# A mixture's last combining stage: one weighted sum of three terms, on VectorE and ScalarE before, as products with diagonal matrices on TensorE after

## The chip, the cores and the metric

The kernel runs on one NeuronCore of a Trainium2 chip. The metric is device time in microseconds for one execution, the median of several runs. Profiles come from one execution each, recorded by the hardware profiler. Engines are called TensorE (PE; its weight loads are PEld), VectorE (DVE), ScalarE (ACT), GpSimd (POOL) and SyncE (SP, which here only issues transfers).

## The reference

Four layers work on x, 2 x 2048 rows of 256 numbers: linear attention, a feed-forward block, causal attention, and the feed-forward block again. The change concerns the end of the last one. A layer norm gives xn; a dense branch and two chosen experts of eight work on it, and a gate mixes them:

```python
abel_out = gelu(xn @ abel_w + abel_b)
topw = softmax(top2(xn @ moe_gate_w + moe_gate_b))
moe_out  = topw[0] * expert_0(xn) + topw[1] * expert_1(xn)     # then three fixed rotations
gate  = sigmoid(concat(abel_out, moe_out) @ gc_w + gc_b)
mixed = abel_out * (1 - gate) + moe_out * gate
return residual + mixed
```

The rotations are folded into the experts' weights. So for each row the output is residual + a0 y0 + a1 y1 + s d, where y0 and y1 are the two experts' results, d is the dense row, a0 and a1 are the gate times the experts' weights, and s is one minus the gate.

## The kernel before

The 4096 rows are 32 tiles of 128 rows (one row to a partition), in NG = 8 groups of GT = 4 tiles. `mixture(r)` is the feed-forward block; r = 1 is the last layer. It normalises, routes rows to experts through DRAM, runs 71 slots of 128 rows through the experts (TensorE's products, lines 1436 to 1476), scatters their results to DRAM by an indirect transfer (line 1224), and then combines.

This last stage is the only one that the change touches. Each engine has its program written out by hand; semaphores order them. Arrays: `xs` holds the residual rows, `ab` the dense rows, `res` is a ring of RING = 4 buffers, each with a group's two results per row; column C of a result row carries its share of the gate's sum. `bank` is PSUM, eight banks of 512 numbers to a partition, which this stage does not use.

- SyncE, line 1278, loads a group's results into a ring buffer (1 MB each). From group 4 on it waits until `x2` says that the group four earlier is finished. After the eighth load it issues the eight stores of `xs` to the output (line 1283), each when its group is finished.
- VectorE, per group g: the gate's argument z in four small operations (lines 1161 to 1171), a wait for ScalarE's exponential of it (line 1341), then 1 + e (line 1175), its reciprocal (1178), and the factors `gw2` = a0, a1 (1182) and `shut` = s (1183).
- ScalarE, for each tile: `copy` (line 170), a1 y1 in place in `res`, and after the next group's exponential s d in place in `ab`; each is a 128x256 copy with a factor for each partition.
- VectorE, one group later, `results`: a0 y0 + a1 y1 (line 1137, one for each tile); two groups later, `dense_part`: `xs` + s d (line 1145, two tiles at once) and `whole`: `xs` + the sum of the results (line 1154, two tiles at once), which counts `x2`.

VectorE interleaves these with the small operations of the group at hand, so that each small one's result is ready when the next asks for it. TensorE has no work in the stage.

Of the kernel before, what the change touches and what calls it, by code (L numbers as in the profile page):

```python
# [19 lines left out]
P = 128  # L20
# [5 lines left out]
def build(nc, d, out):  # L26
# [6 lines left out]
    T = B * N  # L33
# [5 lines left out]
    NG = NT // GT  # L39
# [9 lines left out]
    with ctx:  # L49
# [805 lines left out]
        def mixture(r):  # L855
# [16 lines left out]
            done = rt.take(E, dt=I32)  # L872
            ntile, tincl, ends = rt.take(E), rt.take(E), rt.take(E)
            cmpn, cmpt, weight = rt.take(E, NT), rt.take(SLOTS, E - 1), rt.take(SLOTS, E - 1)
            tf, row, used = rt.take(SLOTS), rt.take(SLOTS), rt.take(SLOTS)
            z, gate, shut = ([rt.take(GT) for _ in range(2)] for _ in range(3))
            zz, gw2 = ([rt.take(GT, 2) for _ in range(2)] for _ in range(2))
# [15 lines left out]
            if r == 0:  # L893
# [19 lines left out]
            z_ok, ez_ok, gate_ok, y2_ok, xab_ok, y1_ok, x2_ok, o_st = (  # L913
                s("z"), s("ez"), s("gate"), s("y2"), s("xab"), s("y1"), s("x2"), s("stored"))
            sab_ok = s("shut_dense")
# [21 lines left out]
            with nc.Block() as block:  # L937
                @block.vector
                def _(v):
# [192 lines left out]
                    def results(g, t):  # L1132

                        if 0 <= g < NG:
                            q, i = res[g % RING], g * GT + t
                            v.wait_ge(y2_ok, i + 1)
                            v.scalar_tensor_tensor(q[:, t, 0, 0:C], q[:, t, 0, 0:C], gw2[g % 2][:, t, 0:1], q[:, t, 1, 0:C],  # L1137
                                                   ALU.mult, ALU.add).then_inc(y1_ok, 1)

                    def dense_part(g, h):  # L1140

                        if g >= 0:
                            v.wait_ge(sab_ok, GT * g + HALF * (h + 1))
                            i = slice(g * GT + h * HALF, g * GT + (h + 1) * HALF)
                            v.tensor_tensor(xs[:, i, :], xs[:, i, :], ab[:, i, :], ALU.add).then_inc(xab_ok, 1)  # L1145

                    def whole(g, h):

                        if g >= 0:
                            v.wait_ge(xab_ok, 2 * g + h + 1)  # L1150
                            v.wait_ge(y1_ok, GT * g + HALF * (h + 1))
                            i = slice(g * GT + h * HALF, g * GT + (h + 1) * HALF)
                            o = xs[:, i, :]
                            v.tensor_tensor(o, o, res[g % RING][:, h * HALF:(h + 1) * HALF, 0, 0:C], ALU.add).then_inc(x2_ok, 1)  # L1154

                    for g in range(NG + 2) if r == 1 else ():
                        u = g % 2
                        if g < NG:
# [3 lines left out]
                            small(v.tensor_reduce(z[u], zz[u], AX.X, ALU.add))  # L1162
                            dense_part(g - 2, 0)
                            results(g - 1, 0)
                            v.wait_ge(dve, n)
                            small(v.scalar_tensor_tensor(z[u], z[u], gcb[:], zab[:, tiles(g)], ALU.add, ALU.add))
                            dense_part(g - 2, 1)
                            results(g - 1, 1)
                            v.wait_ge(dve, n)

                            v.tensor_scalar(z[u], z[u], -87.0, None, ALU.max).then_inc(z_ok, 1)
                            results(g - 1, 2)
                            results(g - 1, 3)
                            v.wait_ge(ez_ok, g + 1)
                            small(v.tensor_scalar(gate[u], z[u], 1.0, None, ALU.add))
                            whole(g - 2, 0)
                            v.wait_ge(dve, n)
                            small(v.reciprocal(gate[u], gate[u]))
                            whole(g - 2, 1)
                            v.wait_ge(dve, n)  # L1180
                            after(v, sab_ok, GT * (g - 1))
                            v.tensor_tensor(gw2[u], wts[:, tiles(g), :], cols(gate[u], 2), ALU.mult).then_inc(gate_ok, 1)
                            v.tensor_tensor(shut[u], z[u], gate[u], ALU.mult).then_inc(gate_ok, 1)
                            v.wait_ge(gate_ok, 2 * (g + 1))
                        else:
                            for h in range(2):
                                dense_part(g - 2, h)
                            for t in range(GT):
                                results(g - 1, t)
                            for h in range(2):  # L1190
                                whole(g - 2, h)
# [36 lines left out]
                def _(sp):  # L1228
# [47 lines left out]
                    for g in range(NG) if r == 1 else ():  # L1276
                        after(sp, x2_ok, 2 * (g - RING + 1))
                        sp.dma_start(res[g % RING].rearrange("p t k c -> p t (k c)"), y[:, tiles(g), :]).then_inc(y_ld[g % RING], 16)
# [8 lines left out]
                def _(act):  # L1287
# [45 lines left out]
                    for g in range(NG + 1) if r == 1 else ():  # L1333
                        h = g - 1
                        if g >= 1:
                            act.wait_ge(gate_ok, 2 * (h + 1))
                            for t in range(GT):
                                copy(act, res[h % RING][:, t, 1, 0:C], res[h % RING][:, t, 1, 0:C], gw2[h % 2][:, t, 1:2]).then_inc(y2_ok, 1)
                        if g < NG:
                            act.wait_ge(z_ok, g + 1)  # L1340
                            act.activation(z[g % 2], z[g % 2], ACT.Exp, scale=-1.0).then_inc(ez_ok, 1)
                        if g >= 1:
                            for t in range(GT):
# [680 lines left out]
```

## Time and profile before

| | us |
|---|---|
| median of 3 runs | 1424.03 (1423.05 to 1424.71) |
| the profiled execution, its own time | 1424.87 |
| its span, first to last instruction | 1423.2 |
| TensorE busy in the span | 1152.3 (81%) |
| VectorE busy | 811.7 (57%) |
| ScalarE busy | 548.4 (39%) |
| GpSimd busy | 412.7 (29%) |
| mean granted TensorE clock | 0.897 of 2.4 GHz |

The profile's busy times are sums over the whole span; they say nothing of a single stage. For one stage its stretch, its timeline by engine and the chain of work that ended last are read. The granted clock is 1.00 (2.4 GHz) or 0.50 (1.2 GHz) at any moment, and a figure between is a mean over a stretch. A timeline's row may hold several like instructions (x4); its length then runs from the start of the first to the end of the last, and pipelined ones overlap.

### The profile page before, as it was taken

How to read it: one execution, taken by the hardware profiler on the slowest of the kernel's cores; microseconds unless marked ns; L12 is line 12 of the kernel's file. 1: busy time of each engine (PE TensorE's matmuls, PEld its weight loads, DVE VectorE, ACT ScalarE, POOL GpSimd, SP SyncE). 2: the span in 40 equal slices, each digit the busy share in tenths (PEclk: the TensorE clock that was granted, in tenths of full speed). 3: DMA queues.
4: the chain of work that ended last, by engine and by line, in shares of the span. 5: the costliest groups of instructions: out<-in, count | busy, mean ns of one | idle time of the engine just before them, and what ended most of it. 6: DMA issues, size and time to landing. Idle time of an engine off the chain costs nothing. (4 is left out here: it accounts for less than half of the span.)

```text
span 1423.2 us, 25600 instructions
## 1 busy us (share of the span) xinstructions
PE 1152.3 (81%) x7238; PEld 999.7 (70%) x7239; DVE 811.7 (57%) x2637; ACT 548.4 (39%) x1093; POOL 412.7 (29%) x478
## 2 busy tenths in 40 slices
PE   5796996982799999963799989997970999999930
PEld 5664674871688888862689878896860888888830
DVE  6435664886344554435776667545773445445448
ACT  1111562441355455541233333332440445554545
POOL 3001110477344444420000000001676344444410
PEclk9897997696799999996899999998885999999975
DMA  8400242258542332224011101000476753333347
GB/s 289 144 0 0 90 164 103 84 210 257 181 148 86 100 89 86 85 81 162 1 45 46 45 3 44 1 0 1 167 247 194 273 184 101 103 100 104 102 170 237
DMA packets 75430, 161.09 MB, mean 113 GB/s; under 512 B 11270, under 2 KB 36562, under 8 KB 75354
## 3 DMA queue, kind: packets, MB, share of 16 engines
q1 hardware_dynamic: 54794, 104.93, 21.5%
q0 software_dynamic: 19776, 54.45, 12.3%
q8 instruction: 37, 0.61, 0.2%
q10 hardware_dynamic: 784, 0.79, 0.2%
q14 instruction: 39, 0.32, 0.1%
HBM read 88.66 MB, written 71.47 MB: 113 GB/s over the span
## 5 line engine op out<-in xcount | busy, mean ns | idle before, releaser
L1436 PE MATMUL bank<-ew,rows 128*128 x852 | 307.8, 361 | 4.4 <-DVE rows L1083 2.7
L1438 PE MATMUL bank<-ew,rows 128*128 x852 | 272.5, 320 | 0.0
L1437 PE MATMUL bank<-low_in,rows 128*128 x852 | 272.3, 320 | 0.0
L1224 POOL DMA_INDIRECT results<-xh x142 | 141.6, 997 | 311.2 <-DVE xh L1103 296.5
L1436 PEld LDWEIGHTS bank<-ew,rows 128*128 128x128 f32 x852 | 162.8, 191 | 17.0 <-issue 10.7
L1438 PEld LDWEIGHTS bank<-ew,rows 128*128 128x128 f32 x852 | 160.7, 189 | 11.7
L1083 DVE SCALAR_TENSOR_TENSOR rows<-bank,rows 128x256 fp32r<-128x256 f32 x142 | 60.3, 424 | 188.7 <-ACT rows L175 188.7
L1437 PEld LDWEIGHTS bank<-low_in,rows 128*128 128x128 f32 x852 | 162.2, 190 | 6.8
L606 POOL TENSOR_TENSOR work<-work,mhalf 128x8 f32<-128x8 f32 (+1 forms) x20 | 37.9, 1894 | 402.9 <-DVE work L599 402.9
L1112 DVE TENSOR_TENSOR rows<-bank,rows 128x512 fp32r<-128x512 f32 x142 | 98.2, 691 | 97.9 <-ACT rows L170 97.9
L1321 ACT ACTIVATE xh<-bank 128x512 f32<-128x512 f32 x142 | 84.9, 598 | 150.6 <-PE bank L1438 149.3
L1205 POOL DMA_INDIRECT slots_in<-xh,work x128 | 127.1, 993 | 49.3 <-issue 35.9
L170 ACT ACTIVATE xh<-bank 128x256 f32<-128x256 f32 (+1 forms) x181 | 76.7, 430 | 112.0 <-PE bank L473 69.1
L1868 PE MATMUL bank<-values,shares 128*128 128x256 f32 x816 | 111.4, 288 | 2.6 <-DVE shares L1695 2.6
L170 ACT ACTIVATE rows<-bank 128x512 fp32r<-128x512 f32 x142 | 84.9, 598 | 70.7 <-PE bank L1462 70.7
L1445 PE MATMUL bank<-ident,xh 128*128 128x128 f32 x284 | 55.2, 277 | 66.1 <-DMA xh<-slots_in 66.1
L1868 PE MATMUL bank<-keys,queries 128*128 128x512 f32 (+2 forms) x480 | 105.7, 373 | 0.0
L1868 PEld LDWEIGHTS bank<-values,shares 128*128 128x128 f32 x816 | 101.6, 190 | 5.0 <-DVE shares L1695 4.2
L1369 PE MATMUL bank<-abw,work 128*128 128x256 f32 (+1 forms) x512 | 100.7, 348 | 4.2 <-ACT ab L1303 2.4
L1369 PEld LDWEIGHTS bank<-abw,work 128*128 128x128 f32 x512 | 90.6, 220 | 15.2 <-ACT ab L1303 4.7
L1445 PEld LDWEIGHTS bank<-ident,xh 128*128 128x128 f32 x284 | 39.1, 142 | 86.4 <-issue 71.4
L1868 PEld LDWEIGHTS bank<-keys,queries 128*128 128x128 f32 x480 | 84.4, 192 | 13.0
(315 smaller groups left out, 2060.0 us busy)
## 6 DMA issues: line engine op xcount, KB each, us to landing
xh<-slots_in POOLq DMA_DIRECT2D x142, 129.0 KB, 2.5
low_in<-low SPq DMA_DIRECT2D x32, 512.0 KB, 4.7
xh<-results SPq DMA_DIRECT2D x14, 1032.0 KB, 5.4
residual<-xs SPq DMA_DIRECT2D x16, 512.0 KB, 6.5
dense<-ab SPq DMA_DIRECT2D x16, 512.0 KB, 6.6
xs<-residual SPq DMA_DIRECT2D x16, 512.0 KB, 3.6
ab<-dense SPq DMA_DIRECT2D x9, 512.0 KB, 4.9
xs<-in_L_attn_a_x_dram SPq DMA_DIRECT2D x4, 1024.0 KB
```

The lines of the kernel that those rows point to most:

```text
L170: return eng.activation(o, i, ACT.Copy, scale=scale)
L1083: v.scalar_tensor_tensor(f32r(q[:, 1]), bank[:, k % 2, 0:C], 1.0, q[:, 0], ALU.add, ALU.subtract).then_inc(xrT_ok, 1)
L1112: v.tensor_tensor(f32r(q[:, 1]), bank[:, 4 + k % 2, :], q[:, 0], ALU.subtract).then_inc(hidT_ok, 1)
L1205: pool.indirect_dma_start(out=xg, out_offset=bass.IndirectOffsetOnAxis(ap=slot[:, k, t:t + 1], axis=0), in_=xh[:, t, :], in_offset=None).t ...
L1224: pool.indirect_dma_start(out=yg, out_offset=bass.IndirectOffsetOnAxis(ap=back[j % RING], axis=0), in_=yr[j % RING], in_offset=None).then_ ...
L1321: act.activation(hid[k % 2], bank[:, 2 + k % 2, :], ACT.Gelu).then_inc(hid_ok, 1)
L1369: last = pe.matmul(o, xT[g % 2][:, c, t * P:(t + 1) * P], abw[:, c, some], start=(c == 0), stop=(c == KC - 1))
L1436: pe.matmul(o, hi, f32r(high(c)), start=(c == 0), stop=False)
L1437: pe.matmul(o, hi, f32r(low(c)), start=False, stop=False)
L1438: last = pe.matmul(o, lo, f32r(high(c)), start=False, stop=(stop and c == chunks[-1]))
L1445: last = pe.transpose(bank[:, k % 2, c * P:(c + 1) * P], xr[k % RING][:, c * P:(c + 1) * P], ident[:])
L1868: last = pe.matmul(o, f32r(left(x)), f32r(right(y)), start=(start and q == 0), stop=(stop and q == 2), skip_group_check=True)
```

## The change

ScalarE no longer scales rows. For each tile it makes three diagonal matrices in `dg`: the 128x128 identity times a0, a1 and s, 12 copies for a group. TensorE takes them as weights and multiplies them with y0, y1 and d, adding the three in PSUM: three f32 products of 128x256 for a tile, two tiles to a bank, two banks for a group, and two such pairs in turn. VectorE's `whole` then adds a bank to `xs`, one group after the gate; `results` and `dense_part` are gone, and so is the second group of delay. A ring buffer is free when TensorE has read it (`mix_ps`), not when `whole` is done. `dg` lies in 3072 numbers per partition of the scratch array that the routing used before.

```diff
@@ -870,11 +870,15 @@
             prod = rt.take(C, dt=BF16)
             ones, total = rt.take(NT), rt.take(E)
             done = rt.take(E, dt=I32)
+            z, gate, shut = ([rt.take(GT) for _ in range(2)] for _ in range(3))
+            zz, gw2 = ([rt.take(GT, 2) for _ in range(2)] for _ in range(2))
+
+            dg = Arena(work[:, T - 2 * 3 * GT * P:T])
+            assert rt.at <= T - 2 * 3 * GT * P
+            dg = [dg.take(3 * GT, P) for _ in range(2)]
             ntile, tincl, ends = rt.take(E), rt.take(E), rt.take(E)
             cmpn, cmpt, weight = rt.take(E, NT), rt.take(SLOTS, E - 1), rt.take(SLOTS, E - 1)
             tf, row, used = rt.take(SLOTS), rt.take(SLOTS), rt.take(SLOTS)
-            z, gate, shut = ([rt.take(GT) for _ in range(2)] for _ in range(3))
-            zz, gw2 = ([rt.take(GT, 2) for _ in range(2)] for _ in range(2))
             RING = 4
             x = Arena(flat(xh))
             x.take(2 * 2 * (KC + HC) * P)
@@ -910,9 +914,8 @@
             RETURNED = ((xs, xs_out), (ab, ab_out)) if r == 1 else ((xs, xs_out),)
             hidT_ps, hhigh_ok, hidT_ok, dn_ps, y_ok = s("hidT_ps"), s("hhigh"), s("hidT"), s("down_ps"), s("y")
             y_ld = [s(f"results_loaded{k}") for k in range(RING)]
-            z_ok, ez_ok, gate_ok, y2_ok, xab_ok, y1_ok, x2_ok, o_st = (
-                s("z"), s("ez"), s("gate"), s("y2"), s("xab"), s("y1"), s("x2"), s("stored"))
-            sab_ok = s("shut_dense")
+            z_ok, ez_ok, gate_ok, x2_ok, o_st = s("z"), s("ez"), s("gate"), s("x2"), s("stored")
+            dg_ok, mix_ps = s("diagonals"), s("mix_ps")
             FIRST = 2 * RING - 1
             TURNS = (SLOTS - 1 - FIRST) // RING
             HALF = GT // 2
@@ -1129,66 +1132,35 @@
                         n += 1
                         ins.then_inc(dve, 1)
 
-                    def results(g, t):
-
-                        if 0 <= g < NG:
-                            q, i = res[g % RING], g * GT + t
-                            v.wait_ge(y2_ok, i + 1)
-                            v.scalar_tensor_tensor(q[:, t, 0, 0:C], q[:, t, 0, 0:C], gw2[g % 2][:, t, 0:1], q[:, t, 1, 0:C],
-                                                   ALU.mult, ALU.add).then_inc(y1_ok, 1)
-
-                    def dense_part(g, h):
+                    def whole(g, h):
 
                         if g >= 0:
-                            v.wait_ge(sab_ok, GT * g + HALF * (h + 1))
+                            v.wait_ge(mix_ps, 2 * g + h + 1)
                             i = slice(g * GT + h * HALF, g * GT + (h + 1) * HALF)
-                            v.tensor_tensor(xs[:, i, :], xs[:, i, :], ab[:, i, :], ALU.add).then_inc(xab_ok, 1)
-
-                    def whole(g, h):
-
-                        if g >= 0:
-                            v.wait_ge(xab_ok, 2 * g + h + 1)
-                            v.wait_ge(y1_ok, GT * g + HALF * (h + 1))
-                            i = slice(g * GT + h * HALF, g * GT + (h + 1) * HALF)
-                            o = xs[:, i, :]
-                            v.tensor_tensor(o, o, res[g % RING][:, h * HALF:(h + 1) * HALF, 0, 0:C], ALU.add).then_inc(x2_ok, 1)
-
-                    for g in range(NG + 2) if r == 1 else ():
+                            o = xs[:, i, :].rearrange("p t c -> p (t c)")
+                            v.tensor_tensor(o, o, bank[:, 2 * (g % 2) + h, :], ALU.add).then_inc(x2_ok, 1)
+
+                    for g in range(NG + 1) if r == 1 else ():
                         u = g % 2
                         if g < NG:
                             v.wait_ge(y_ld[g % RING], 16 * (g // RING + 1))
                             v.wait_ge(spilled[g % 4], BACK + 32 * (g // 4 + 1))
                             then(v.tensor_tensor(zz[u], res[g % RING][:, :, :, C], wts[:, tiles(g), :], ALU.mult))
-                            small(v.tensor_reduce(z[u], zz[u], AX.X, ALU.add))
-                            dense_part(g - 2, 0)
-                            results(g - 1, 0)
-                            v.wait_ge(dve, n)
-                            small(v.scalar_tensor_tensor(z[u], z[u], gcb[:], zab[:, tiles(g)], ALU.add, ALU.add))
-                            dense_part(g - 2, 1)
-                            results(g - 1, 1)
-                            v.wait_ge(dve, n)
+                            then(v.tensor_reduce(z[u], zz[u], AX.X, ALU.add))
+                            then(v.scalar_tensor_tensor(z[u], z[u], gcb[:], zab[:, tiles(g)], ALU.add, ALU.add))
 
                             v.tensor_scalar(z[u], z[u], -87.0, None, ALU.max).then_inc(z_ok, 1)
-                            results(g - 1, 2)
-                            results(g - 1, 3)
+                            whole(g - 1, 0)
                             v.wait_ge(ez_ok, g + 1)
-                            small(v.tensor_scalar(gate[u], z[u], 1.0, None, ALU.add))
-                            whole(g - 2, 0)
-                            v.wait_ge(dve, n)
-                            small(v.reciprocal(gate[u], gate[u]))
-                            whole(g - 2, 1)
-                            v.wait_ge(dve, n)
-                            after(v, sab_ok, GT * (g - 1))
+                            then(v.tensor_scalar(gate[u], z[u], 1.0, None, ALU.add))
+                            then(v.reciprocal(gate[u], gate[u]))
+                            after(v, dg_ok, 2 * (g - 1))
                             v.tensor_tensor(gw2[u], wts[:, tiles(g), :], cols(gate[u], 2), ALU.mult).then_inc(gate_ok, 1)
                             v.tensor_tensor(shut[u], z[u], gate[u], ALU.mult).then_inc(gate_ok, 1)
-                            v.wait_ge(gate_ok, 2 * (g + 1))
+                            whole(g - 1, 1)
                         else:
                             for h in range(2):
-                                dense_part(g - 2, h)
-                            for t in range(GT):
-                                results(g - 1, t)
-                            for h in range(2):
-                                whole(g - 2, h)
+                                whole(g - 1, h)
 
                 @block.gpsimd
                 def _(pool):
@@ -1274,7 +1246,7 @@
                             sp.wait_ge(spilled[k], BACK + 16 * NG // 4)
                     y = yg[0:2 * T, :].rearrange("(t p k) c -> p t (k c)", p=P, k=2)
                     for g in range(NG) if r == 1 else ():
-                        after(sp, x2_ok, 2 * (g - RING + 1))
+                        after(sp, mix_ps, 2 * (g - RING + 1))
                         sp.dma_start(res[g % RING].rearrange("p t k c -> p t (k c)"), y[:, tiles(g), :]).then_inc(y_ld[g % RING], 16)
                     if r == 1:
                         o = out.rearrange("b (n p) c -> p (b n) c", p=P)
@@ -1330,19 +1302,17 @@
                     high_x(0, 0)
                     over_tiles(act, step)
                     copy_y(SLOTS - 1, (SLOTS - 1) % RING, (SLOTS - 1) // RING)
-                    for g in range(NG + 1) if r == 1 else ():
-                        h = g - 1
-                        if g >= 1:
-                            act.wait_ge(gate_ok, 2 * (h + 1))
-                            for t in range(GT):
-                                copy(act, res[h % RING][:, t, 1, 0:C], res[h % RING][:, t, 1, 0:C], gw2[h % 2][:, t, 1:2]).then_inc(y2_ok, 1)
-                        if g < NG:
-                            act.wait_ge(z_ok, g + 1)
-                            act.activation(z[g % 2], z[g % 2], ACT.Exp, scale=-1.0).then_inc(ez_ok, 1)
-                        if g >= 1:
-                            for t in range(GT):
-                                i = h * GT + t
-                                copy(act, ab[:, i, :], ab[:, i, :], shut[h % 2][:, t:t + 1]).then_inc(sab_ok, 1)
+                    for g in range(NG) if r == 1 else ():
+                        act.wait_ge(z_ok, g + 1)
+                        act.activation(z[g % 2], z[g % 2], ACT.Exp, scale=-1.0).then_inc(ez_ok, 1)
+                        act.wait_ge(gate_ok, 2 * (g + 1))
+                        for t in range(GT):
+                            after(act, mix_ps, 2 * (g - 2) + t // HALF + 1)
+                            parts = (gw2[g % 2][:, t, 0:1], gw2[g % 2][:, t, 1:2], shut[g % 2][:, t:t + 1])
+                            for k, part in enumerate(parts):
+                                last = copy(act, dg[g % 2][:, 3 * t + k, :], ident[:], part)
+                            if t % HALF == HALF - 1:
+                                last.then_inc(dg_ok, 1)
 
                 @block.tensor
                 def _(pe):
@@ -1503,6 +1473,18 @@
                     last_expert = expert(SLOTS - 1)
                     down_first(SLOTS - 1, SLOTS - 1, last_expert)
                     down_second(SLOTS - 1, SLOTS - 1, last_expert)
+
+                    for g in range(NG) if r == 1 else ():
+                        for t in range(GT):
+                            if t % HALF == 0:
+                                pe.wait_ge(dg_ok, 2 * g + t // HALF + 1)
+                                after(pe, x2_ok, 2 * (g - 2) + t // HALF + 1)
+                            o = bank[:, 2 * (g % 2) + t // HALF, t % HALF * C:(t % HALF + 1) * C]
+                            src = (res[g % RING][:, t, 0, 0:C], res[g % RING][:, t, 1, 0:C], ab[:, g * GT + t, :])
+                            for k in range(3):
+                                last = pe.matmul(o, dg[g % 2][:, 3 * t + k, :], src[k], start=(k == 0), stop=(k == 2))
+                            if t % HALF == HALF - 1:
+                                last.then_inc(mix_ps, 1)
```

VectorE's order within a group, for group 3. Before (xh is `res`, a_var counts VectorE's own small operations):

```order
L1166 SCALAR_TENSOR_TENSOR work<-work,gcb 128x4 [waits a_var]
L1145 TENSOR_TENSOR xs<-xs,ab 128x512 [waits m1_shut_dense]
L1137 SCALAR_TENSOR_TENSOR xh<-xh,work 128x256 [waits m1_y2]
L1171 TENSOR_SCALAR work<-work 128x4 [waits a_var]
L1137 SCALAR_TENSOR_TENSOR xh<-xh,work 128x256 [waits m1_y2] x2
L1175 TENSOR_SCALAR work<-work 128x4 [waits m1_ez]
L1154 TENSOR_TENSOR xs<-xs,xh 128x512 [waits m1_y1,m1_xab]
L1178 RECIPROCAL work<-work 128x4 [waits a_var]
L1154 TENSOR_TENSOR xs<-xs,xh 128x512 [waits m1_y1,m1_xab]
L1182 TENSOR_TENSOR work<-work 128x8 [waits m1_shut_dense,a_var]
L1183 TENSOR_TENSOR work<-work 128x4
```

And now, from the start of group 3 to its last addition, where bank is PSUM:

```order
L1148 TENSOR_TENSOR work<-xh,work 128x8 [waits m1_spilled3,m1_results_loaded3]
L1149 TENSOR_REDUCE work<-work 128x4 [waits a_var]
L1150 SCALAR_TENSOR_TENSOR work<-work,gcb 128x4 [waits a_var]
L1152 TENSOR_SCALAR work<-work 128x4 [waits a_var]
L1141 TENSOR_TENSOR xs<-xs,bank 128x512 [waits m1_mix_ps]
L1155 TENSOR_SCALAR work<-work 128x4 [waits m1_ez]
L1156 RECIPROCAL work<-work 128x4 [waits a_var]
L1158 TENSOR_TENSOR work<-work 128x8 [waits m1_diagonals,a_var]
L1159 TENSOR_TENSOR work<-work 128x4
L1141 TENSOR_TENSOR xs<-xs,bank 128x512 [waits m1_mix_ps]
```

The two kinds of big operations on `xh` and `ab` are gone. The first addition (of group 2's first half) stands between the argument of the gate and the wait for the exponential; the second stands behind the gate.

ScalarE, group 2's exponential and what surrounds it, before:

```order
L1341 ACTIVATE work<-work 128x4 [waits m1_z]
L170 ACTIVATE ab<-ab,work 128x256 x4
L170 ACTIVATE xh<-xh,work 128x256 [waits m1_gate]
L170 ACTIVATE xh<-xh,work 128x256 x3
L1341 ACTIVATE work<-work 128x4 [waits m1_z]
```

And now the same group (ident is the identity, work holds `dg`):

```order
L1307 ACTIVATE work<-work 128x4 [waits m1_z]
L170 ACTIVATE work<-ident,work 128x128 [waits m1_mix_ps,m1_gate]
L170 ACTIVATE work<-ident,work 128x128 x2
L170 ACTIVATE work<-ident,work 128x128 [waits m1_mix_ps]
L170 ACTIVATE work<-ident,work 128x128 x2
L170 ACTIVATE work<-ident,work 128x128 [waits m1_mix_ps]
L170 ACTIVATE work<-ident,work 128x128 x2
L170 ACTIVATE work<-ident,work 128x128 [waits m1_mix_ps]
L170 ACTIVATE work<-ident,work 128x128 x2
```

The exponential of a group used to stand between the two kinds of copies of the group before; now it follows all twelve diagonals of the group before, and the twelve of its own follow it.

TensorE had nothing after its last product of the experts. Now, first group (xh is `res`):

```order
L1446 MATMUL bank<-eb2p,sel 128x256
L1485 MATMUL bank<-xh,work 128x256 [waits m1_diagonals]
L1485 MATMUL bank<-xh,work 128x256
L1485 MATMUL bank<-ab,work 128x256
L1485 MATMUL bank<-xh,work 128x256 x2
L1485 MATMUL bank<-ab,work 128x256
L1485 MATMUL bank<-xh,work 128x256 [waits m1_diagonals]
```

Six products wait for the diagonals of two tiles; the stage has 16 such sixes.

## Rows read from the trace of the kernel before

**Rows 1.** Page: the span of the profiled execution.

```profile
span 1423.2 us, 25600 instructions
```

**Rows 2.** Stretches: length, busy us (instructions) by engine, clock, DMA.

```profile
1384.00:1400.00 16.00, 0.00 (x0) 0.00 (x0) 15.65 (x54) 11.23 (x29) 0.00 (x0) 0.50 0.51 166
```

**Rows 3.** Chain of waits, last stage: start, length, what.

```profile
1402.14 5.19 DMA xh<-results
...
1407.42 1.12 issue
```

**Rows 4.** Timeline of ScalarE: start, length, instruction, idle before.

```profile
1378.02 0.21 ACT L1341 ACTIVATE work<-work 128x4 f32<-128x4 f32 x1 [11.17 <-DVE work L1171]
1378.95 1.70 ACT L170 ACTIVATE xh<-xh,work 128x256 f32<-128x256 f32 x4 [0.72 <-DVE work L1183]
1381.30 0.21 ACT L1341 ACTIVATE work<-work 128x4 f32<-128x4 f32 x1 [0.65 <-DVE work L1171]
1381.42 1.69 ACT L170 ACTIVATE ab<-ab,work 128x256 f32<-128x256 f32 x4
...
1413.41 1.71 ACT L170 ACTIVATE xh<-xh,work 128x256 f32<-128x256 f32 x4 [0.47 <-DVE work L1183]
```

**Rows 5.** Timeline of VectorE, last stage.

```profile
1378.26 0.17 DVE L1175 TENSOR_SCALAR work<-work 128x4 f32<-128x4 f32 x1 [0.27 <-ACT work L1341]
...
1378.76 0.15 DVE L1183 TENSOR_TENSOR work<-work 128x4 f32<-128x4 f32 x1
...
1418.62 1.28 DVE L1154 TENSOR_TENSOR xs<-xs,xh 128x512 f32<-128x512 f32 x2
```

**Rows 6.** VectorE's groups, last stage: count, busy, mean ns, idle before.

```profile
L1137 DVE SCALAR_TENSOR_TENSOR xh<-xh,work 128x256 f32<-128x256 f32 x32 | 14.4, 478 | 0.0
```

**Rows 7.** f32 products of 128x256: timeline, and ns min/median/max.

```profile
175.34 0.68 DVE L694 TENSOR_TENSOR xh<-bank,ew 128x512 f32<-128x512 f32 x1
...
176.17 1.96 PE L803 MATMUL bank<-xh 128*128 128x256 f32 x8 [0.98 <-DVE xh L694]
...
L803 PE MATMUL bank<-xh x96: 379/379/483, 161.3 to 221.0; 128*128 128x256 f32 x96
...
136.55 3.78 PE L803 MATMUL bank<-xh 128*128 128x256 f32 x8 [0.75 <-ACT xh L170]
...
L803 PE MATMUL bank<-xh x16: 631/634/792, 136.6 to 145.0; 128*128 128x256 f32 x16
```

**Rows 8.** ScalarE's groups of copies, whole span, by form.

```profile
L170 ACT ACTIVATE xh<-bank 128x256 f32<-128x256 f32 x142 | 54.6, 385 | 42.6 <-PE bank L1476 42.6
...
L170 ACT ACTIVATE ab<-ab,work 128x256 f32<-128x256 f32 x32 | 13.5, 493 | 0.0
...
L170 ACT ACTIVATE shares<-bank 128x128 fp32r<-128x128 f32 x8 | 2.2, 275 | 4.3 <-PE bank L1926 4.3
```

**Rows 9.** Line 954: VectorE adds a PSUM bank; ns min/median/max.

```profile
L954 DVE TENSOR_TENSOR xs<-xs,bank x16: 674/680/689, 241.0 to 298.0; 128x512 f32<-128x512 f32 x16
```

**Rows 10.** Timeline of TensorE: float32r products of width 256.

```profile
1320.79 0.28 PE L1438 MATMUL bank<-ew,rows 128*128 x1
...
1320.91 0.28 PE L1436 MATMUL bank<-ew,rows 128*128 x1
```

**Rows 11.** Stretches with TensorE partly busy; the clock stands behind POOL.

```profile
43.00:47.00 4.00, 3.33 (x8) 2.73 (x9) 1.72 (x3) 0.00 (x0) 0.00 (x0) 0.52 1.10 348
47.00:51.00 4.00, 4.00 (x20) 3.51 (x20) 1.70 (x3) 0.00 (x0) 0.00 (x0) 1.00 0.84 268
...
326.00:330.00 4.00, 2.58 (x12) 1.92 (x11) 3.55 (x21) 1.37 (x2) 3.09 (x4) 1.00 1.03 401
...
1056.00:1060.00 4.00, 2.92 (x27) 2.72 (x26) 2.84 (x16) 1.11 (x2) 2.97 (x4) 1.00 1.05 297
1060.00:1064.00 4.00, 4.00 (x13) 3.21 (x12) 3.58 (x19) 0.00 (x0) 3.08 (x3) 0.57 1.03 376
```

**Rows 12.** Timeline of TensorE: the rest inside the last two stretches.

```profile
1059.39 4.98 PE L1369 MATMUL bank<-abw,work 128*128 128x256 f32 x14 [1.08 <-ACT ab L1303]
```

## Prediction

> **What bounds the kernel now.** I read the page's span first, then the busy time by stretches of the last stage, its chain of waits, the timelines of ScalarE and VectorE there, and last the rows elsewhere that price the new operations. The change touches only the last combining stage, the final 50 us or so of a span of 1423.2 us [rows 1]; so the question is what ends last in it. The stretch from 1384 to 1400 us answers: VectorE is busy 15.65 of 16.00 us, ScalarE 11.23, TensorE not at all, at a granted clock of 0.50, the lower of its two levels [rows 2]. VectorE is the bound, and the chain of waits adds some waiting for loads of the results: a 5.19 us transfer, then 1.12 us in which VectorE has nothing to do, before the last group [rows 3]. Of what VectorE does there, the 32 weighted sums of line 1137 (14.4 us) go away [rows 6], and so do the 16 additions of dense rows of line 1145.
>
> The stage is best timed by ScalarE. It starts the products of a group as soon as that group's gates are there: group 0 at 1378.95, group 7 at 1413.41 [rows 4] (eight such rows in all), so seven rounds took 34.46 us, 4.92 each. After the last start VectorE works on until 1418.62 + 1.28 = 1419.90 [rows 5], a tail of 6.49 us; the span ends 3.3 us later, with the last store.
>
> **The change, part by part.** Everything up to group 0's gates stays, so the first start stays at 1378.95.
>
> *ScalarE.* Per group, 8 scaled copies of 128x256 go and 12 of 128x128 come. Four of the old ones take 1.70 us [rows 4], one alone lasts 0.49 [rows 8]: (1.70 - 0.49)/3 = 0.403 from start to start. A copy from PSUM takes 385 ns with 256 columns and 275 with 128 [rows 8], so 128 fewer columns save 0.11 and leave 0.293: I take 0.295 from start to start, and 0.493 - 0.11, about 0.386, for the last. Bounds: 0.40, as if the narrower tile saved nothing; below, the line from the tiny 128x4 exponential, after which the next copy starts 0.12 later (1381.30 to 1381.42) [rows 4], to 0.40 at 256 columns gives 0.26. I stay at 0.295, since it comes from rows that differ in just this width.
>
> *TensorE.* Each group gets 12 products of 128x256 f32, each with weights of its own. The same form runs elsewhere: eight in 1.96 us at the higher clock, where one alone lasts 0.379, and eight in 3.78 at the lower, where one lasts 0.634 [rows 7]. From start to start that is (1.96 - 0.379)/7 = 0.226 or (3.78 - 0.634)/7 = 0.45. The first starts 0.15 after VectorE's result is written (175.34 + 0.68 to 176.17) [rows 7]. Six products, half a group, so take 0.15 + 1.96 - 2 x 0.226 = 1.66 us, or 0.15 + 3.78 - 2 x 0.45 = 3.03.
>
> *VectorE.* Per half group one addition of a PSUM bank to the residual remains. Such an addition takes 680 ns [rows 9], like the SBUF ones of line 1154, of which two take 1.28 [rows 5]: 0.60 from start to start, 0.69 alone. From the first gate operation to ScalarE's first product it was 0.69 (1378.26 [rows 5] to 1378.95 [rows 4]); that stays.
>
> *The new round.* The order of VectorE's program decides: the first half's addition of group g-1 stands ahead of the wait for the exponential of group g. So from one start to the next the chain is: six diagonals (5 x 0.295 + 0.386 = 1.86), half a group on TensorE (1.66), a hand-over (0.05, estimated from ScalarE, which starts at 1378.95 on what VectorE finished at 1378.76 + 0.15 [rows 5]), the addition (0.60), the gate (0.69): **4.86 us at the higher clock, 6.23 at the lower**. ScalarE alone would need 12 x 0.295 = 3.54 and then 0.93 from the exponential to the next copy (1378.02 to 1378.95 [rows 4]), 4.47: it isn't last. So a VectorE that loses two of its three big jobs gains 0.06 us a round: a new chain through three engines is as long as the old queue of one.
>
> *Clock.* TensorE enters the stage at 0.50 [rows 2]. With its first 12 products it is busy for some 5 us on end. Earlier such products ran at 0.52 over one stretch of 4 us and at 1.00 over the next [rows 11]. So I take group 0's first half at the lower level and all later ones at the higher.
>
> *Sum.* The start of group 7 is 1378.95 + 6.23 + 6 x 4.86 = 1414.34, 0.93 later than now. The tail after it: 12 diagonals (11 x 0.295 + 0.386 = 3.63), half a group (1.66), 0.05, the last addition (0.69): 6.03, 0.46 less than the 6.49 now. **+0.5 us.** The profiled execution took 1424.87, 0.84 above the median of the runs; on the median that is 1424.03 + 0.5 = **1424.5 us**.
>
> *At no cost.* The results' buffers come free when TensorE has read them instead of when VectorE has added: group 6's load can then be issued when group 2 is summed, near 1395, and land some 6 us later, while its use comes after 1404. The load waits of [rows 3] vanish; but they lie in the 4.92 that the new chain replaces. If that cover went, the waits would come back at about 1 us each. SyncE issues all loads ahead of the first store in both, so no store moves to the end. The residual's last store is 3.3 us behind the last addition as before. VectorE's second additions follow the gate and hide beside the next diagonals. ScalarE's waits before a diagonal and TensorE's before a bank look two groups back, long done.
>
> **Rivals.** *TensorE stays at 1.2 GHz (slower).* Every round is then 6.23: start of group 7 at 1422.56, tail 1.86 + 3.03 + 6 x 0.45 + 0.05 + 0.69 = 8.33, end 1430.89, +11: **1435 us**. It decides if the activity of the first round does not raise the clock. Against it: the rise of [rows 11].
>
> *The clock comes and goes (slower).* At the higher level TensorE is busy about 3 of 4.86 us and rests once for 1.6 us in a round. In a stretch with 2.92 of 4.00 busy at 1.00, the following one has 0.57 [rows 11], though the one rest between was 1.08 [rows 12]; in another, 2.58 of 4.00 busy, it held 1.00 throughout [rows 11]. So both happen near this load. The Trainium skill, TensorE: Matmul & The Clock Gate, section Why this matters for your kernels, asks only that no long idle gap lie between bursts; by that this stage would stay at the higher level, and [rows 12] speak against it. Each further round at the lower level costs 6.23 - 4.86 = 1.37; two put the time outside the noise, three give +4.6: **1428.6 us**.
>
> *ScalarE's copies are shorter and the clock rises at once (faster).* With 0.26 and all rounds at the higher level: round 4.69, start of group 7 at 1411.78, tail 5.65, end 1417.43, 2.5 less: **1421.6 us**. For it: the old width-independent share may be as small as the exponential suggests. Against: TensorE starts at 0.50.
>
> *The f32 products cost four float32r ones (slower).* Two float32r products of the same width start 0.12 apart (1320.79, 1320.91) [rows 10]. At 4 x 0.12 = 0.48 in place of 0.226, half a group takes 1.27 more, six rounds 7.6, the tail with twelve such products 2.4, about +10.5 in all: 1434.5. The very form of the change runs at 0.226 [rows 7], which leaves this little room. The Trainium skill, FP8 and Floating Point Precision, section TensorE Precision Notes, counts four passes for true FP32. By the rows it is 1.9 times a float32r product, so the trace disagrees.
>
> *The copies cost their old 0.40.* ScalarE then bounds: 12 x 0.40 + 0.93 = 5.73 a round, 0.87 more in six rounds, about 0.5 in the first and 1.2 in the tail: 1431. The two widths of [rows 8] are against it; it is the outer bound of that price.
>
> **How the numbers follow.** A difference of 0.2%, 2.85 us, is about what a measurement of this kernel can tell from none. The forecast (higher clock from the second round, at most one relapse) gets 0.60; the clock that comes and goes, 0.18; 1.2 GHz throughout, 0.10; the products at 0.48, 0.02; the copies at 0.40, 0.02; the faster case, 0.08, of which a part stays within 0.2%. So faster 0.06, same 0.62, slower 0.32. The range runs from the faster case, 1421.5, to 1431, which takes in up to four relapses and leaves out 1.2 GHz throughout.
>
> **What would show it.** Right: 12 diagonals of about 0.3 us each, starts of groups 4.8 to 5.0 apart after a first round near 6.3, VectorE idle until the sum of each first half, no wait on a load after group 1. Wrong: rounds near 6.3 with a clock of 0.50; rounds below 4.6, which would mean that VectorE's addition no longer stands between TensorE and the gate; or a difference outside the last 50 us.

## The result, and the profile after the change

The changed kernel takes 1436.25 us (median of 8 runs, 1434.25 to 1438.56) against 1424.15 us (8 runs, 1423.05 to 1426.12): a ratio of 1.0084, with a 95% interval of 1.0073 to 1.0095. It is slower by 12 us, where the forecast said +0.5 us and the range ended at 1431.

The profiled execution took 1433.89 us, of which the span is:

```profile
span 1432.3 us, 25969 instructions
```

The first diagonals start at 1376.37 us, 2.6 us before ScalarE's first scaled copies in the execution of before [rows 4], so the stages are compared by their length and not by the clock of the span: from ScalarE's first copy of group 0 to the end of the last addition it was 1419.90 - 1378.95 = 40.95 us [rows 4, 5], and it is 1428.94 - 1376.37 = 52.57 us now. The 11.6 us between them are the loss. (The two profiled executions differ by only 9.0 us, since the part ahead of the stage, whose work the change does not touch, was 2.6 us shorter in this one.) The timeline of ScalarE after the change (start, length, instruction, idle before) shows where the rounds went:

```profile
1375.45 0.20 ACT L1307 ACTIVATE work<-work 128x4 f32<-128x4 f32 x1 [10.75 <-DVE work L1152]
1376.37 3.61 ACT L170 ACTIVATE work<-ident,work 128x128 f32<-128x128 f32 x12 [0.72 <-DVE work L1159]
1379.89 0.19 ACT L1307 ACTIVATE work<-work 128x4 f32<-128x4 f32 x1
1384.28 3.61 ACT L170 ACTIVATE work<-ident,work 128x128 f32<-128x128 f32 x12 [4.20 <-DVE work L1159]
1387.80 0.19 ACT L1307 ACTIVATE work<-work 128x4 f32<-128x4 f32 x1
1390.37 3.61 ACT L170 ACTIVATE work<-ident,work 128x128 f32<-128x128 f32 x12 [2.39 <-DVE work L1159]
```

The twelve diagonals take 3.61 us, as forecast (3.63), and the exponential follows at once. Then ScalarE waits for VectorE's gate: 4.20 us in the first round, 2.39 in every later one. From start to start the first round is 7.91 us and the others 6.09 to 6.10, where 6.23 and 4.86 were forecast and 4.92 was the mean before. The chain of waits (start, length, what ended last) says what stands between two such starts; here are the first two rounds and the end:

```profile
1376.37 1.87 ACT work L170 x6
1378.29 4.68 PE bank L1485 x12
1382.99 0.69 DVE xs L1141
1383.68 0.09 DVE work L1155
1383.79 0.19 DVE work L1156
1384.01 0.17 DVE work L1158
1384.17 0.09 DVE work L1159
1384.28 1.87 ACT work L170 x6
1386.19 2.87 PE bank L1485 x12
1389.09 0.69 DVE xs L1141
...
1422.76 5.46 PE bank L1485 x24
1428.25 0.69 DVE xs L1141
```

The steps are those of the forecast's round: six diagonals, half a group on TensorE, the addition, the gate. Only one of them has another length. Half a group takes TensorE 2.87 us at the higher clock and 4.68 in the first round, where 1.66 and 3.03 had been put. The "x12" is the clue: half a group is **six** products in the program, and the trace shows **twelve** rows for them. TensorE's timeline shows the rate, at the lower clock in the first two rows and at the higher in the last two (rows merged by operand):

```profile
1378.29 2.08 PE L1485 MATMUL bank<-xh,work 128*128 128x256 f32 x4 [15.32 <-ACT work L170]
1380.15 1.06 PE L1485 MATMUL bank<-ab,work 128*128 128x256 f32 x2
...
1386.19 1.13 PE L1485 MATMUL bank<-xh,work 128*128 128x256 f32 x4 [0.65 <-ACT work L170]
1387.16 0.59 PE L1485 MATMUL bank<-ab,work 128*128 128x256 f32 x2
1387.59 1.02 PE L1485 MATMUL bank<-xh,work 128*128 128x256 f32 x4
```

The one product with dense rows (two rows of the trace) takes from 1387.16 to 1387.59, 0.43 us, and 0.86 at the lower clock (1380.15 to 1381.01). The stretches below (length, busy us and instructions of TensorE, its weight loads, VectorE, ScalarE and GpSimd, granted clock, DMA) show that the clock is not the cause: TensorE enters the stage at 0.50, is at 1.00 from 1384 on, and stays there, as forecast.

```profile
1364.00:1376.00 12.00, 0.00 (x0) 0.00 (x0) 1.00 (x6) 0.90 (x2) 0.96 (x1) 0.54 0.78 262
1376.00:1380.00 4.00, 1.71 (x4) 1.45 (x5) 1.03 (x7) 3.63 (x13) 0.00 (x0) 0.50 1.04 396
1380.00:1384.00 4.00, 4.00 (x15) 3.31 (x15) 0.94 (x3) 0.08 (x1) 0.00 (x0) 0.75 0.45 168
...
1390.00:1410.00 20.00, 17.98 (x80) 14.48 (x78) 7.84 (x34) 12.47 (x44) 0.00 (x0) 1.00 0.59 176
```

So the loss adds up by the forecast's own terms: six rounds of 6.09 for 4.86 give +7.4, the first one of 7.91 for 6.23 gives +1.7, and the tail of 8.09 (1420.85 to 1428.94) for 6.03 gives +2.1. Unrounded that is 11.1 us beyond the forecast's +0.5, together the 11.6 us that the stage grew by.

### The profile page after: what moved, and what is told of

It reads as the page before. It is cut to its first block and busy times, and to the rows that moved or that the text cites. A ratio compares the mean times of both kernels' runs of the same rounds, so it can differ in the third digit from the quotient of the medians.

```text
span 1432.3 us, 25969 instructions
## 1 busy us (share of the span) xinstructions
PE 1194.7 (83%) x7430; PEld 1035.2 (72%) x7431; DVE 793.3 (55%) x2589; ACT 550.5 (38%) x1125; POOL 414.1 (29%) x478
```

## The experiments

The theory after this reading: an f32 product of 128x256 costs TensorE 0.43 us at the higher clock, in two rows of the trace, because of its number format, and the order of VectorE's program puts half a group of such products into the chain of every round. Two rivals had to be told from it: that products cost what the forecast said and the loss lies in the hand-over between engines or in reading the banks; and that the price comes from each product's fresh diagonal, whatever the number format.

Four kernels on one chip, where the kernel before took 1423.21 us (21 runs, 1421.17 to 1425.79):

**The addition behind the gate.**

```diff
-                            whole(g - 1, 0)
                             v.wait_ge(ez_ok, g + 1)
...
+                            whole(g - 1, 0)
                             whole(g - 1, 1)
```

> The changed kernel with one edit: VectorE's first addition of the group before stands behind the gate of this group instead of ahead of it. Theory (each f32 product costs TensorE 0.43 us, two rows of 0.216, so a half-group takes 2.59 us and is too long to stand in the chain of every round): the round is freed from that half and falls to what TensorE needs by itself, 24 rows of 0.216 us, so ScalarE's starts lie about 5.2 us apart instead of 6.09, TensorE's idle 0.65 us a round goes, and the time falls by 7 x 0.9 = 6 us, to about 1430 us. Rival (products cost what the prediction said, 0.226 us each, and the loss came from where the addition stands or from reading the banks): with the addition out of the way the round falls to ScalarE's own 4.5 us, and the time to about 1424 to 1425 us.

Measured: 1429.26 us (1427.33 to 1429.88), ratio 1.0042 (1.0028 to 1.0056). From the third group on ScalarE starts 5.18 us apart (1390.36, 1395.54, 1400.72, ...). TensorE does not stop between its first product and its last; this is the chain of waits, and below it a stretch of the stage:

```profile
1378.38 1.87 ACT work L170 x6
1380.30 43.92 PE bank L1485 x192
1424.24 0.69 DVE xs L1141
```

```profile
1390.00:1410.00 20.00, 20.00 (x94) 17.53 (x93) 9.96 (x39) 15.07 (x51) 0.00 (x0) 1.00 0.69 224
```

TensorE is busy for 20.00 of 20.00 us at full clock, and 5.18 us for twelve products is 0.432 each. The rival's 4.5 us a round is out of reach while TensorE alone needs 5.18. The addition's place had cost 6.0 us, both by the medians, each against the kernel before that was timed with it (12.1 and 6.05 us more), and by the stages (52.57 us, and 1378.38 to 1424.93 here). What is left over the kernel before is the price of the products: 5.18 us a round, where that kernel needs 4.92, and more in the first ones at the lower clock.

**One product of three.** The second result and the dense rows are left out; the diagonals are all made.

```diff
-                            for k in range(3):
+                            for k in range(1):
-                                last = pe.matmul(o, dg[g % 2][:, 3 * t + k, :], src[k], start=(k == 0), stop=(k == 2))
+                                last = pe.matmul(o, dg[g % 2][:, 3 * t + k, :], src[k], start=True, stop=True)
```

> The changed kernel with only the first of a tile's three products on TensorE (it leaves out the second result and the dense rows); all twelve diagonals are still made. Theory (0.43 us a product): a half-group falls from twelve rows to four, from 2.87 us to 4 x 0.216 + 0.28 = 1.14 us in the chain, the chain of a round to 1.87 + 0.04 + 1.14 + 0.02 + 0.60 + 0.69 = 4.36 us, under ScalarE's own 3.61 + 0.86 = 4.47 us, so starts lie 4.4 to 4.5 us apart, and with a shorter first round and a shorter end the time is about 1420 us (1418 to 1423). Rival (products at 0.226 us, with some 1.2 us a round lost in the hand-over between TensorE and VectorE): four products fewer in a half take 0.9 us from the round, which stays at 5.2 us, and the time at about 1429 us.

Measured: 1423.71 us (1421.32 to 1425.54), ratio 1.0002 (0.9993 to 1.0011). This is 3.7 us over the theory's value and just outside its 1418 to 1423, and the mean round, 4.93 us, lies between the theory's 4.4 to 4.5 and the rival's 5.2. The chain of waits tells them apart, with a round of either kind:

```profile
1381.57 1.87 ACT work L170 x6
1383.44 0.04 issue
1383.48 1.15 PE bank L1485 x4
1384.65 0.69 DVE xs L1141
...
1387.92 2.09 PE bank L1485 x4
1390.00 0.02 issue
1390.03 0.69 DVE xs L1141
```

The granted clock of these two rounds stands behind GpSimd's (x0):

```profile
1381.57:1386.00 4.43, 2.32 (x8) 1.39 (x8) 2.56 (x10) 3.71 (x13) 0.00 (x0) 0.89 0.66 211
1386.00:1391.32 5.32, 4.18 (x10) 2.41 (x9) 2.51 (x10) 3.71 (x14) 0.00 (x0) 0.50 0.72 225
```

Half a group takes 1.15 us (1.14 expected) where the clock is up, and the start after it comes 4.43 us after the one before, ScalarE's own bound. It takes 2.09 us where the clock is down, and those rounds are 5.31 us. Of the seven rounds four were slow (those that start at 1376.26, 1386.00, 1391.32 and 1396.63), and the last addition was late in the same way (a tail of 6.47 us). The hand-over is 0.02 us in both kinds, so the rival falls. What the expectation missed is the clock: with less to do, TensorE lost it again and again.

**The same products in bf16.** Diagonals and operand are bf16 and the operand has no meaning; the number of products, their fresh weights and all waits are those of the changed kernel.

```diff
-src = (res[g % RING][:, t, 0, 0:C], res[g % RING][:, t, 1, 0:C], ab[:, g * GT + t, :])
+src = (prod, prod, prod)
...
-last = pe.matmul(o, dg[g % 2][:, 3 * t + k, :], src[k], start=(k == 0), stop=(k == 2))
+last = pe.matmul(o, dg[g % 2][:, 3 * t + k, :].bitcast(BF16)[:, 0:P], src[k], start=(k == 0), stop=(k == 2))
...
-last = copy(act, dg[g % 2][:, 3 * t + k, :], ident[:], part)
+last = copy(act, dg[g % 2][:, 3 * t + k, :].bitcast(BF16)[:, 0:P], ident[:], part)
```

> The changed kernel with as many products, as many fresh diagonals and the same waits, but diagonals written as bf16 and multiplied with a bf16 tile of no meaning in place of the results and dense rows: only the number format of the products differs. Theory (the price is the passes of an f32 product): the trace shows one row for each product instead of two, six in a half, about 0.12 us apart at the high clock; a half-group costs 6 x 0.12 + 0.28 = 1.0 us in the chain (1.7 at the low clock), ScalarE's 4.47 us bounds the round (4.2 to 4.9), and the time is about 1419 to 1423 us. Rival (the price is that each product needs a freshly loaded diagonal, or comes from the wait for banks and diagonals): the six products of a half still take 2.5 us or more, rounds stay at about 6.1 us, and the time at 1436 us.

Measured: 1421.68 us (1419.19 to 1422.81), ratio 0.9987 (0.9978 to 0.9996). TensorE's timeline has six rows for six products:

```profile
1398.53 0.83 PE L1485 MATMUL bank<-work 128*128 128x256 bf16 x6 [1.49 <-ACT work L170]
...
1402.96 1.46 PE L1485 MATMUL bank<-work 128*128 128x256 bf16 x6 [1.53 <-ACT work L170]
```

The shortest single row of this line is 0.272 us and the longest 0.421, so from start to start a product takes (0.83 - 0.272)/5 = 0.11 us at the higher clock and (1.46 - 0.421)/5 = 0.21 at the lower. The f32 products took 0.432 and 0.86: four times as long, at both levels. A fresh diagonal for each product is not the price by itself. Rounds are 4.70 us, and 4.43 in the one where the clock was up. The expectation held; it had left the clock open, which was 0.50 in most rounds.

This run also makes the diagonals quicker to load (a load of weights lasts 0.10 us in bf16 and 0.19 in f32 at the higher clock), so by itself it doesn't tell the price of f32 products from that of loading f32 weights. Rows of the kernel before do. Line 825 multiplies f32 weights of the same 128x128 with 128 columns in place of 256, at a granted clock of 1.00:

```profile
179.17 1.86 PEld L825 LDWEIGHTS bank<-ab 128*128 128x128 f32 x16
179.28 1.95 PE L825 MATMUL bank<-ab 128*128 128x128 f32 x16
...
L825 PE MATMUL bank<-ab x128: 273/275/276, 146.9 to 222.9; 128*128 128x128 f32 x128
```

Its 64 products leave 128 rows as well, each with its own load, and from start to start a row takes (1.95 - 0.275)/15 = 0.11 us, half of 0.216. So loads can follow each other every 0.11 us, and at these two widths the price goes with the number of columns multiplied, not with the loads.

**TensorE with two of the three.** A version for speed: VectorE keeps a0 y0, off TensorE's way. The lines below are the main ones of a larger edit: there are three pairs of banks, ScalarE's next exponential moves between the two halves of the diagonals, and a load of results waits for VectorE as well as TensorE. What each of these is worth by itself was not tried.

```diff
+v.scalar_tensor_tensor(o, res[g % RING][:, t, 0, 0:C], gw2[g % 2][:, t, 0:1], o, ALU.mult, ALU.add)
...
-                            whole(g - 1, 0)
+                            whole(g - 2, 0)
...
-parts = (gw2[g % 2][:, t, 0:1], gw2[g % 2][:, t, 1:2], shut[g % 2][:, t:t + 1])
+parts = (gw2[g % 2][:, t, 1:2], shut[g % 2][:, t:t + 1])
...
-src = (res[g % RING][:, t, 0, 0:C], res[g % RING][:, t, 1, 0:C], ab[:, g * GT + t, :])
+src = (res[g % RING][:, t, 1, 0:C], ab[:, g * GT + t, :])
```

> A version that is made for speed: TensorE sums only the second result and the dense rows of a tile (two products, eight diagonals a group, three pairs of banks), VectorE multiplies and adds the first result into xs as before the change did with both, adds the bank two groups later, and ScalarE's exponential of the next group stands between the two halves of the diagonals. Theory: TensorE needs 16 rows of 0.216 us = 3.5 us a group and stands in no chain, VectorE four products of 0.45 us, two additions of 0.69 us and some 0.7 us of small work = 3.9 us, ScalarE eight copies of 0.29 us, one exponential and a wait for the gate = 3 to 3.5 us, so a round takes 3.7 to 4.1 us against 6.09, and the time is about 1415 to 1419 us, below both kernels. Rival (the loss comes from handing work to TensorE at all: reading banks, waits for diagonals): a round stays over 4.9 us, and the time at 1424 us or above.

Measured: 1417.47 us (1415.62 to 1417.68), ratio 0.9961 (0.9948 to 0.9975): faster than both kernels. ScalarE's first diagonals start at 1377.36 for group 0 and at 1404.89 for group 7, 3.93 us a round. A stretch of the stage, then the longest pieces of its chain of waits:

```profile
1390.00:1406.00 16.00, 15.97 (x71) 12.71 (x69) 14.81 (x56) 10.85 (x38) 0.00 (x0) 1.00 0.99 328
```

```profile
1377.36 1.29 ACT work L170 x4
1378.69 16.25 PE bank L1512 x64
1394.95 5.64 DMA xh<-results
1402.60 0.78 DVE xs L1139 x2
1406.22 3.73 PE bank L1512 x16
1409.98 0.69 DVE xs L1149
```

TensorE (15.97 of 16.00) and VectorE (14.81) now work beside each other, and one load of results stands in the chain, for 5.64 us: it followed a group's end on TensorE, which sets its buffer free. Most of it lay behind other work; VectorE stood idle for 0.57 us before that group:

```profile
1401.23 0.17 DVE L1156 TENSOR_TENSOR work<-xh,work 128x8 f32<-128x8 f32 x1 [0.57 <-DVE work L1175]
```

Two kernels on another chip, where the kernel before took 1423.93 us (9 runs, 1421.57 to 1426.19), asked what the low clock at the start is worth. Both have this edit, the first in the changed kernel and the second in the version just told:

```diff
+                    for _ in range(30) if r == 1 else ():
+                        pe.matmul(bank[:, 5, 0:C], ident[:], ew1[:, 0, 0, 0:C], start=True, stop=True)
                     for g in range(NG) if r == 1 else ():
```

> The changed kernel with thirty f32 products of no use on TensorE (identity by expert weights into a bank that nobody reads) between its last expert slot and the first diagonal product, so that it doesn't stand idle there for 15 us. Theory: the granted clock stays at the high level, the thirty take about 30 x 0.43 = 13 us, which is the length of the gap, and the first half-group costs 2.87 us in the chain in place of 4.68, so the first round falls from 7.91 to about 6.1 us, every later round stays at 6.09, and the time falls by 1.8 us, to about 1434.4 us; a share of that is lost if the thirty end after the first diagonals are ready. Rival (the first half is slow for another reason than the clock, such as result loads on their way): the first half stays at 4.7 us, and the time at 1436 us.

Measured: 1434.83 us (1433.31 to 1436.78), ratio 1.0078 (1.0064 to 1.0092), which by itself is not told from 1.0084. The timelines decide. TensorE's:

```profile
1363.74 13.12 PE L1478 MATMUL bank<-ew,ident 128*128 128x256 f32 x60
1379.49 1.13 PE L1487 MATMUL bank<-xh,work 128*128 128x256 f32 x4 [2.64 <-ACT work L170]
```

The thirty products show as 60 rows and take 13.12/30 = 0.437 us each, with one and the same weight all through, which the trace shows loaded anew for each row: the price once more, with no wait between the products. The first half-group then takes 2.87 us, as in all other rounds, and ScalarE's second start follows 6.10 us after its first (1377.58, 1383.68) in place of 7.91; the stage is 50.77 us long (1377.58 to 1428.35) in place of 52.57. So the first round's extra 1.8 us was the clock, and the rival is out.

> The version with two products a tile on TensorE, with the same thirty products ahead of the stage. In the run without them the first fourteen or so rows took 0.43 us each in place of 0.216, and TensorE then ended the chain without a gap from 1378.7 to 1394.9 us and again at the end. Theory: the first group costs 1.6 us less on TensorE, part of which the loads of results take back (one of them stood in the chain already, for 5.64 us), so the time falls by 0.5 to 1.6 us, to about 1416 to 1417 us. Rival (loads of results or VectorE bound the stage): no difference from the version without, 1417.5 us.

Measured: 1415.89 us (1414.99 to 1419.05), ratio 0.9940 (0.9927 to 0.9954). Its interval overlaps with that of the version without (0.9948 to 0.9975), so a gain of its own is likely, not settled. (In the version without, about ten rows, not fourteen, took 0.43 us.) Its profiled execution, the slowest of its five runs, shows no gain: TensorE is at the higher clock from the start, but the stage is 33.7 us long (1380.33 to 1414.05) where the version without has 33.3 (1377.36 to 1410.67), and VectorE stood idle for 1.92 us before group 4, whose first operation waits for its results, where the version without has 0.61:

```profile
1393.25 0.17 DVE L1156 TENSOR_TENSOR work<-xh,work 128x8 f32<-128x8 f32 x1 [1.92 <-issue]
```

## Why the prediction was wrong

The step that failed is TensorE's term: "from start to start that is (1.96 - 0.379)/7 = 0.226", worked out as if the eight rows of [rows 7] were eight products. They are four: line 803 stands in two nested loops of two turns each, and every f32 product leaves two rows in the trace. So a product costs 0.43 us, not 0.226, and 0.86 to 0.90 at the lower clock, not 0.45, and the half-group that stands in every round took 2.87 us, not 1.66. The same slip made the rival "f32 products cost four float32r ones" look refuted by the trace, at a chance of 0.02, when its 1434.5 us was close to what came: it put 0.48 for the product, took +1.27 us a round where +1.23 was measured, and left out the first round's 1.7 us. The 4 x 0.12 of [rows 10] was near the 0.432 measured, and the "1.9 times" set against it was half of the true ratio, 0.432/0.12 = 3.6 to a float32r product and 0.432/0.11 = 3.9 to a bf16 one.

The Trainium skill, FP8 and Floating Point Precision, section TensorE Precision Notes, counts four passes for true FP32. The ratios to bf16 measured here, 3.9 at the higher clock and 4.1 at the lower, agree with it, though the trace shows rows (two for a product) and not passes; the prediction's sentence that the trace disagrees was wrong.

Point by point:

- *Place and form.* The loss lies in the last stage (11.6 us there in the profiled executions, 12.1 by the medians), and the round has the chain that the prediction gave, link by link: 1.87 + 0.04 + 2.87 + 0.02 + 0.69 + 0.60 = 6.09 us, the last of them the gate's four operations with the step to ScalarE (addition and gate together 1.29, as forecast).
- *ScalarE.* Twelve diagonals in 3.61 us against 3.63; the bound of 4.47 for ScalarE alone is seen as 4.43 in the run with one product.
- *VectorE and hand-over.* Right to about 0.1 us. Second additions stayed out of the chain. What was not weighed is that the first addition's place is a choice: behind the gate it cost 6.0 us less. At the price that was forecast the same move would have been worth 0.4 us a round, to ScalarE's 4.47.
- *Clock.* The first half-group began at the lower level and all later rounds ran at the higher: as forecast, but in part by luck, since TensorE was busy for 17.98 of 20.00 us and not for 3 of 4.86. With fewer or cheaper products, in the runs with one product and with bf16, the clock did come and go, as that rival said.
- *Loads.* No load stands in the chain after group 0's: right. In the faster version, with rounds of 3.93 us, VectorE waits for them again, for 0.61 us before group 4 and 0.57 before group 7.
- *Tail.* 8.09 in place of 6.03 us: the second half of group 7 waits for TensorE, not for diagonals, so the tail carries two halves of the mis-sized term (5.46 us for 24 rows).
- *Range.* It was built from clock states and the price of copies; the price that decided had been left outside it, with 0.02.

## What to carry to other kernels

Before a duration is divided by a count of rows, compare that count with the instructions of the program; for f32 products the trace showed two rows each, and the price was four times that of bf16, so that one with a diagonal takes about as long as VectorE's own multiplication and addition of the same size: 0.43 us, and 0.29 for its diagonal besides, where line 1137 took 14.4/32 = 0.45 [rows 6]. When work is handed to another engine, find where its result is waited for: one addition ahead of the gate put TensorE's half-group into every round, and moved behind it the round fell to TensorE's own need. Sharing the sum between the engines so that a round takes 3.93 us, with TensorE's products out of the gate's chain, was worth 5.7 us against the kernel before.

## What the runs showed of the hardware

- One f32 product of 128x256 shows as two rows, 0.216 us apart at the higher clock: 192 rows for 96 products, 60 for 30. With 128 columns the rows lie 0.11 us apart (line 825 of the kernel before), and a bf16 product of 128x256 is one row, 0.11 us from the next.
- The clock was at 0.50 in four of seven rounds with one product a tile, where TensorE's rests in the rows from 1378 to 1399 us were 0.62 to 1.49 us; behind the thirty extra products it stayed at 1.00 through a rest of 2.64 us, as this stretch of that run shows (columns as in the stretches above):

```profile
1376.00:1380.00 4.00, 1.36 (x6) 0.88 (x6) 1.86 (x11) 2.62 (x10) 0.00 (x0) 1.00 1.04 395
```

So in these runs the length of a rest alone does not tell what the clock will do; what does was not tried.
